# Fourteen filler stages on TensorE and a new stage order in a one-core decoder layer with four batch threads

## What was changed

TensorE gets a new stage `warm` in threads A and X. A `warm` stage multiplies the bf16 identity with four copies of itself side by side, twice, into a PSUM bank (128 x 512 each); nothing reads the result. Eleven stages of A write into the second bank of `psA`, and none of them runs for the first batch; three of X (before `s` 3, 9 and 15) write into the ring bank of the score that follows. Each waits first, as the code shows. `ring_free` gets one more wait, for the third score. All other stages are as before, and `SCHEDULE` has them in a new order. The list is cut where it holds only solve steps; of the old one, which stands above, the first line is shown.

```diff
     SCHEDULE = [
-        ("X", "norm", 0), ("X", "norm", 1), ("X", "ctx", 0), ("A", "norm", 0), ("R", "onT", 0), ("B", "u", 0),
...
+        ("X", "norm", 0), ("X", "norm", 1), ("X", "ctx", 0), ("R", "onT", 0), ("A", "norm", 0),
+        ("A", "norm", 1), ("A", "norm", 2), ("A", "h0", 0), ("A", "h0", 1), ("B", "u", 0), ("X", "kproj", 0),
+        ("A", "h0", 2), ("A", "h0", 3), ("X", "norm", 2), ("R", "proj", 0), ("X", "split", ("k", 0)),
+        ("B", "s", 0), ("B", "state", 0), ("X", "split", ("k", 1)), ("X", "vproj", 0), ("B", "u", 1),
+        ("A", "warm", (0, 1)), ("A", "warm", (0, 2)), ("A", "warm", (0, 3)), ("X", "h3T", 0), ("A", "h1T", 0),
+        ("B", "s", 1), ("R", "norm", 0), ("R", "norm", 1), ("X", "qproj", 0), ("B", "state", 1), ("B", "u", 2),
+        ("A", "warm", (1, 0)), ("A", "streams", 0), ("X", "split", ("q", 0)), ("B", "s", 2), ("B", "state", 2),
+        ("A", "streams", 1), ("R", "norm", 2), ("A", "qkv", 0), ("B", "u", 3), ("X", "split", ("q", 1)),
+        ("B", "s", 3), ("A", "qkv", 1), ("B", "state", 3), ("B", "u", 4), ("A", "keys", 0), ("B", "s", 4),
+        ("B", "own", 0), ("R", "h5T", 0), ("A", "gates", 0), ("B", "state", 4), ("A", "khat", 0),
+        ("A", "gates", 1), ("A", "gates", 2), ("A", "gates", 3), ("A", "gates", 4), ("A", "gates", 5),
+        ("B", "u", 5), ("A", "khat", 1), ("A", "khat", 2), ("A", "gates", 6), ("A", "decay", 0),
+        ("A", "warm", (2, 1)), ("A", "warm", (2, 3)), ("B", "s", 5), ("B", "state", 5), ("A", "warm", (2, 4)),
+        ("A", "kqT", 0), ("X", "bias", 0), ("R", "route", 0), ("B", "u", 6), ("A", "decay", 1),
+        ("R", "share", 0), ("A", "kqT", 1), ("B", "s", 6), ("B", "state", 6), ("A", "warm", (3, 0)),
+        ("A", "scores", 0), ("X", "s", 0), ("X", "s", 1), ("X", "s", 2), ("X", "warm", 3), ("X", "s", 3),
+        ("X", "s", 4), ("A", "scores", 1), ("X", "s", 5), ("X", "s", 6), ("X", "s", 7), ("B", "u", 7),
+        ("X", "nsplit", (0, 0)), ("X", "nsplit", (0, 1)), ("A", "scores", 2), ("X", "s", 8),
+        ("X", "nsplit", (0, 2)), ("A", "scores", 3), ("X", "nsplit", (0, 3)), ("X", "warm", 9), ("X", "s", 9),
+        ("B", "out", 0), ("A", "gC", 0), ("A", "solve", 0), ("X", "n", 0), ("X", "s", 10), ("A", "solve", 1),
+        ("A", "warm", (5, 0)), ("A", "warm", (5, 1)), ("B", "oT", 0), ("A", "warm", (5, 2)), ("X", "s", 11),
+        ("X", "s", 12), ("X", "s", 13), ("A", "solve", 2), ("X", "s", 14), ("X", "warm", 15), ("A", "solve", 3),
+        ("X", "s", 15), ("A", "solve", 4), ("X", "t", 0), ("X", "nsplit", (1, 0)), ("A", "solve", 5),
+        ("X", "nsplit", (1, 1)), ("A", "solve", 6), ("A", "solve", 7), ("A", "solve", 8), ("X", "t", 1),
+        ("X", "nsplit", (1, 2)), ("A", "solve", 9), ("X", "nsplit", (1, 3)), ("A", "solve", 10),
+        ("B", "proj", 0), ("X", "n", 1), ("X", "t", 2), ("X", "t", 3), ("B", "norm", 0), ("A", "solve", 11),
+        ("B", "norm", 1), ("A", "solve", 12), ("B", "norm", 2), ("B", "norm", 3), ("A", "solve", 13),
+        ("X", "t", 4), ("X", "pv", 0), ("X", "t", 5), ("X", "t", 6), ("X", "t", 7), ("X", "t", 8),
+        ("B", "h2T", 0), ("X", "pv", 1), ("X", "oT", 0), ("A", "solve", 14), ("A", "solve", 15), ("X", "t", 9),
+        ("X", "t", 10), ("B", "mlp", 0), ("A", "solve", 16), ("A", "hand", 0), ("A", "solve", 17),
...
+        ("A", "solve", 33), ("A", "solve", 34), ("B", "mlp", 1), ("A", "solve", 35), ("A", "solve", 36),
+        ("A", "solve", 37), ("A", "solve", 38), ("A", "solve", 39), ("A", "solve", 40), ("A", "solve", 41),
+        ("A", "solve", 42), ("A", "solve", 43), ("A", "solve", 44), ("X", "t", 11), ("A", "solve", 45),
+        ("A", "solve", 46), ("A", "solve", 47), ("A", "solve", 48), ("A", "solve", 49), ("A", "solve", 50),
+        ("A", "solve", 51), ("B", "mlp", 2), ("B", "mlp", 3), ("A", "solve", 52), ("A", "solve", 53),
+        ("A", "solve", 54), ("A", "solve", 55), ("A", "solve", 56), ("A", "solve", 57), ("X", "t", 12),
+        ("A", "solve", 58), ("A", "solve", 59), ("A", "solve", 60), ("X", "pv", 2), ("X", "t", 13),
+        ("A", "solve", 61), ("A", "solve", 62), ("X", "t", 14), ("A", "solve", 63), ("B", "mlp", 4),
+        ("X", "t", 15), ("B", "mlp", 5), ("X", "pv", 3), ("X", "oT", 1), ("A", "apply", 0), ("A", "apply", 1),
+        ("X", "on", 0), ("A", "turn", 0)]
     RING = ([("s", h) for h in range(H // 2 + 2)] + [("n", 0)] + [("s", h) for h in range(H // 2 + 2, H)]
             + [("t", 0), ("t", 1), ("n", 1)] + [("t", h) for h in range(2, H)])
     ring_banks = [psX[:, 0], psX[:, 1], psO[:, 0]]
@@ -1168,6 +1172,27 @@
                               gamE[:, n, hg * P:(hg + 1) * P], lastsel, start=True, stop=True)
             last.then_inc(gC_ps, 1)
 
+        def full_array(bank):
+
+            for _ in range(2):
+                mm(bank.rearrange("p (k t) -> p k t", t=P), ident16[:],
+                   ident16[:].unsqueeze(1).broadcast_to([P, NQ, P]), start=True, stop=True)
+
+        def a_warm(v, b, arg):
+
+            phase, k = arg
+            if first(v):
+                return
+            if phase == 0:
+                pe.wait_ge(wqT_sb, v - 1)
+            elif phase == 2:
+                pe.wait_ge(qkv_sb[NS - 1], v)
+            elif phase == 3:
+                pe.wait_ge(KQT_sb[NS - 1], v)
+            elif phase == 5:
+                pe.wait_ge(gC_sb, v)
+            full_array(psA[:, 1])
+
         def a_apply(v, b, n):
 
             pe.wait_ge(zeroed, 1)
@@ -1297,6 +1322,8 @@
             if at < 0:
                 for o in "qk":
                     pe.wait_ge(stacked[o], v * 16 * len(runs[o]))
+                if at == -1 and not first(v):
+                    pe.wait_ge(h5T_sb, v - 1)
                 return
             before, of = RING[at]
             if before == "s":
@@ -1313,6 +1340,11 @@
                 last = mm(ring_bank("s", h)[:, t * S:(t + 1) * S], stack["q"][:, h, t * P:(t + 1) * P],
                           stack["k"][:, h, :], start=True, stop=True)
             last.then_inc(s_ps, 1)
+
+        def x_warm(v, b, h):
+
+            ring_free(v, "s", h)
+            full_array(ring_bank("s", h))
 
         def x_n(v, b, half):
 
@@ -1383,6 +1415,7 @@
         pipeline(pe, {
             ("A", "h1T"): a_h1T, ("A", "qkv"): a_qkv, ("A", "kqT"): a_kqT, ("A", "scores"): a_scores,
             ("A", "gC"): a_gC, ("A", "apply"): a_apply, ("A", "turn"): a_turn,
+            ("A", "warm"): a_warm, ("X", "warm"): x_warm,
             ("B", "u"): b_u, ("B", "s"): b_s, ("B", "own"): b_own, ("B", "out"): b_out, ("B", "oT"): b_oT,
             ("B", "proj"): b_proj, ("B", "h2T"): b_h2T, ("B", "mlp"): b_mlp,
             ("X", "ctx"): x_ctx, ("X", "kproj"): x_kproj, ("X", "vproj"): x_vproj, ("X", "h3T"): x_h3T,
```

## The computation

```python
x = x + _L0_attn_ref(_layernorm(x, axis=-1), ...)      # gated delta rule, then GELU MLP
x = x + _L0_xattn_ref(_layernorm(x, axis=-1), ctx_768, ...)
x = x + _L0_ffn_ref(_layernorm(x, axis=-1), ...)       # top-k tokens per expert, scatter-add

# the delta rule, per token t (16 heads of 16):
Sst = Sst * g_t[..., None, None]
kS = jnp.einsum('bhk,bhkv->bhv', k_t, Sst)
Sst = Sst + b_t[..., None, None] * jnp.einsum('bhk,bhv->bhkv', k_t, v_t - kS)
o_t = jnp.einsum('bhk,bhkv->bhv', q_t, Sst)
```

## Where the time went without the edit

| | us |
|---|---|
| median of 3 executions | 2082.99 |
| lowest, highest | 2063.87, 2087.71 |
| the profiled execution | 2081.81 |
| its span, first to last instruction | 2080.0 |

### Its profile

How to read it: one execution, slowest core, us unless ns; L and a number is a source line. 1 busy time by engine, 2 the same in 40 slices (tenths; PEclk the granted TensorE clock), 3 DMA queues, 4 the chain that set the end, 5 groups by cost and what they waited for, 6 DMA issues and landing times. The chain is left out here.

```text
span 2080.0 us, 48725 instructions
## 1 busy us (share of the span) xinstructions
PE 1672.0 (80%) x20202; PEld 1184.9 (57%) x20202; DVE 1307.7 (63%) x3381; ACT 799.1 (38%) x1730; POOL 212.4 (10%) x221
## 2 busy tenths in 40 slices
PE   3367988888888898988898989898989785229996
PEld 2245665666566666666666666666666562115553
DVE  3576858585858585959585858585858432572211
ACT  2124544444444444444444444444444242002220
POOL 2010101010101010101000000000000000023542
PEclk7579788878887879888878887887888796559998
DMA  4003030303030303030303030303030302601321
GB/s 131 6 2 57 11 62 16 62 16 62 16 62 16 62 16 62 16 69 8 76 2 75 2 76 2 76 2 76 2 71 2 71 17 51 192 19 34 47 46 20
DMA packets 73762, 88.79 MB, mean 43 GB/s; under 512 B 12448, under 2 KB 66928, under 8 KB 69360
## 3 DMA queue, kind: packets, MB, share of 16 engines
q1 hardware_dynamic: 67296, 76.62, 16.6%
q0 software_dynamic: 6144, 8.52, 2.5%
q10 hardware_dynamic: 144, 0.88, 0.1%
HBM read 60.70 MB, written 25.30 MB: 41 GB/s over the span
## 5 line engine op out<-in xcount | busy, mean ns | idle before, releaser
L911 DVE TENSOR_TENSOR T<-T,tmp 128x30 f32<-128x30 f32 (+14 forms) x480 | 177.4, 370 | 14.5
L913 DVE TENSOR_TENSOR tmp<-A,T 128x30 f32<-128x30 f32 (+14 forms) x480 | 158.0, 329 | 13.0
L1205 PE MATMUL psB<-St,QgT 128*32 128x128 f32 x512 | 100.5, 331 | 39.3 <-DVE St L933 36.1
L1266 PE MATMUL psB<-w,gel 128*128 128x256 f32 x512 | 114.8, 382 | 13.3 <-ACT gel L653 13.3
L923 DVE TENSOR_TENSOR U<-U,psB 32x256 f32<-32x256 f32 x128 | 53.3, 416 | 113.9 <-PE psB L1208 113.2
L1006 DVE TENSOR_REDUCE nmax<-psX 128x2 f32<-128x512 f32 x176 | 116.2, 685 | 13.0 <-PE psX L1313 9.8
L495 POOL TENSOR_TENSOR bg<-gt,gam 128x32 f32<-128x32 f32 x16 | 4.0, 253 | 1107.0 <-DVE gam L876 1107.0
L1259 PE MATMUL psB<-oT,w 128*128 128x256 f32 x512 | 115.3, 384 | 0.7 <-ACT oT L644 0.7
L1266 PEld LDWEIGHTS psB<-w,gel 128*128 128x128 f32 x512 | 96.0, 190 | 30.4 <-ACT gel L653 17.9
L1630 DVE TENSOR_TENSOR y<-ps,bdn 128x256 f32<-128x256 f32 x32 | 13.5, 421 | 157.5 <-PE ps L1699 157.5
L1313 PE MATMUL psX<-k_stack,q_stack 128*128 128x256 bf16 x352 | 93.8, 386 | 20.0 <-DVE nmax L1006 10.4
(11 more groups left out here) (293 smaller groups left out, 3941.2 us busy)
## 6 DMA issues: line engine op xcount, KB each, us to landing
q_stack<-q_scratch SPq DMA_DIRECT2D x128, 128.0 KB, 5.1
k_stack<-k_scratch SPq DMA_DIRECT2D x32, 384.0 KB, 5.5
k_scratch<-k_parts SPq DMA_DIRECT2D x96, 64.0 KB
q_scratch<-q_parts SPq DMA_DIRECT2D x96, 64.0 KB
wdn<-in_L_ffn_W_down SPq DMA_DIRECT2D x8, 640.0 KB
token_table<-hx SPq DMA_DIRECT2D x16, 264.0 KB, 2.2
xt<-in_x SPq DMA_DIRECT2D x16, 256.0 KB, 4.1
k_stack<-k_scratch SPq DMA_DIRECT2D x16, 256.0 KB, 6.4
```

What stands on the lines that cost most here:

```text
L911: ca.note(TT(T[:, s + 1:C, 0:m], T[:, s + 1:C, 0:m], t3, ALU.subtract))
L913: ca.note(TT(t3, A[:, s + 1:C, s:s + 1].broadcast_to([P, n, m]), T[:, s:s + 1, 0:m].broadcast_to([P, n, m]), ALU.mult))
L1205: mm(psB[own, 1, n * D + hg * P:n * D + (hg + 1) * P], QgT[:, n, hg, own], St[:, hg, :], start=(n == 0 and hg == 0), stop=False)
L1266: last = mm(psB[:, 0, n * D:(n + 1) * D], gel[:, fc, n * P:(n + 1) * P], w2[:, fc, :], start=(fc == 0), stop=(fc == NF - 1))
```

## Timing with the edit

The kernel now needs 3.4% less time.

The changed kernel takes 2004.67 us (median of 4 executions, 2002.23 to 2014.78), the kernel before 2080.45 us (4 executions): ratio 0.9656, 95% interval 0.9588 to 0.9724 (estimated over all executions; the quotient of the two medians, 0.9636, lies in the interval). The forecast was 2005 us. A second set of 6 executions gave 0.9667 (0.9639 to 0.9695). The profiled execution took 2002.32 us, its span 2000.5 us.

The account below looks back on a forecast made before the run. TensorE at a lowered clock (35 us of a 103.1 us turn low) was taken as the bound, VectorE as the other. Products +2.0, clock -5.1, order -2.5: -5.6 us a turn, 14 turns -78, forecast 2005 us, range 1930 to 2095.

Parts of the forecast that it names:

- The order: Before the gates' transpose: s 5, state 5 and bias move ahead of routing into VectorE's waits, -2.5 us a turn.
- The routing wait: VectorE's 2.10 us wait for the routing product before the gates' transpose would be gone.
- The products: 28 added products a turn, nine or ten of 14 stages hidden in waits, the rest on the path: +2.0 us.
- in the score ring, where TensorE idles: X stages and the three around the output transposes stand where TensorE idles 1.27 and 1.16 of 6.8 us, awaiting minima.
- Their own wait for the copy of gC: The `warm` stages around the output transposes wait for ScalarE's copy of gC; taken as 0.
- The clock: Half of the 35 us a turn at the low clock comes back, at 0.3 us per us: -5.1 us.
- The output projection ahead of s 0: On TensorE it now delays the turn's first recurrence step, covered by VectorE's other work: 0, bound +1.99 us.
- What the engine does, more than how busy it is: In the turn cut at clock changes, TensorE's kind of work precedes each change, more than its busy share.
- Full-array work: The added 128 x 128 products bring whole-array work to stretches with almost none, giving clock back.
- rival 1: The clock holds nearly throughout: -10.9 us a turn, 1930 us; chance 0.17.
- Rival 2: The products don't lift the clock and their +2.5 us eats the order's -2.5: 2083 us; chance 0.19.
- Rival 3: Products run at the low clock ahead of kqT, scores and minima: +2.5 us a turn, 2118 us; chance 0.14.

Follow-up runs that it names:

- the order alone: Changed kernel with all 14 `warm` stages taken out, against the kernel before: 2030.94 us, 0.979.
- without phase 5: Changed kernel without the three `warm` stages around the output transposes, against the kernel before: 1993.94 us, 0.9605; run again, 1992.97 us, 0.9579.
- the flat kernel: Changed kernel with products on 32 rows and 128 columns, still 512 streamed columns, against the kernel before: 2092.75 us, 1.0062.
- narrow products: Changed kernel with products on 128 rows and 32 columns, still 512 streamed columns, against the kernel before: 2017.08 us, 0.9714.
- in the old order: Kernel before with the 14 `warm` stages put into its old list: 2090.07 us, 1.0052; without the three around the output transposes 2080.95 us, 0.9998.
- two groups: Changed kernel without the four `warm` stages before the keys: 2024.29 us, 0.9724; without the four between keys and first chunk scores: 2033.14 us, 0.9779; against the kernel before.

## Review

### Why the prediction was right, and where not

**The total and the direction** were right: 2005 forecast, 2004.67 measured, -5.6 us a turn forecast, -5.2 in the traces. That the total came so close is luck, as the terms show.

**The order** was -2.5 us a turn, from work moved into VectorE's waits. The routing wait went as said, and it went by the order: 31.6 us over the 14 turns before, 1.9 with the order alone. The order alone brought 0.021 x 2080 = 44 us, 3.1 a turn. What the step left out is that the order by itself gave back 13 us of lost clock a turn. At the forecast's own price of 0.3 that would be more than the whole 3.1, so how much of it is moved work and how much is the clock stays open.

**The products** were +2.0 us with nine or ten of the 14 stages in waits. The step that failed is that phase 5 stands "in the score ring, where TensorE idles" waiting for minima. In the new order VectorE waits there for TensorE. Its waits for scores were 1.5 us over the 14 turns before, 29.0 with the order alone, 36.1 in the changed kernel and 13.2 without phase 5, and those three stages cost 0.9667 - 0.9579 or 18 us, 1.3 a turn. Their own wait for the copy of gC was nothing, as taken: 0.6 us in the whole execution.

**The clock** was -5.1 us: half of 35 us, at 0.3 us per us. The price was near (0.37 between the changed and the flat kernel), the amount was not: 25 of 35 us came back, 13 of them by the order. At 0.37 those 25 are 9 us a turn, an estimate, more than the whole gain of 5.2, so the other two terms together would have cost some 4 us where the forecast had -0.5. The two errors cancelled. What is measured without such a price is products and clock together on top of the order: -3.1 forecast, (0.979 - 0.9656) x 2080 = 28 us or -2.0 a turn measured.

**The output projection ahead of s 0** was taken as 0. The first dSm starts 7.0 us after the turn's start (860.60 - 853.65), where it took 4.7 (899.37 - 894.71). VectorE now waits for the projection itself, 1.12 us in that turn (859.39) and 16.3 us over the 14 turns, where it was 1.9; with the order alone it is 16.3 as well. So the 0 was too low, and the products are not the reason. The first stretch is 0.9 us a turn longer, but an extra recurrence step lies in it too, so the projection's share of that stays open.

**What holds the clock.** "What the engine does, more than how busy it is" is shown by the flat and narrow products for what keeps the clock up. "Full-array work", as I put it, is not needed. What starts a fall is not settled. Each fall in the turns shown comes behind small products and idle time together: TensorE idled 2.0 of 3.8 us before the first and 1.27 of 6.8 us before the second; in the changed kernel both come at a burst of 128 products of 32 x 32, with a gap of 1.26 us behind the first burst (883.22) and of 1.71 us within the second (905.72). No run takes the two apart.

**Rivals.** The turn never reached the 92 us of rival 1. Rival 2 said that the products don't lift the clock; they did, in the old order too, and there it gained no time. Its page rule, the Trainium skill's "TensorE: Matmul & The Clock Gate", section "HAM oscillation — how this bites in real kernels", ties the fall to idle gaps. There are such gaps, of 1.26 and 1.71 us, at the two falls that are left; but from khat to A the flat products leave TensorE no more idle than the narrow ones, 2.9 and 3.3 us a turn, and don't hold the clock as they do, so gaps alone don't explain it. Rival 3's sign, 35 us or more lost a turn, did not come (10 us), but its mechanism is what phase 5 shows: products at the low clock ahead of the minima.

### What to carry to other kernels

Filler on TensorE paid here where the clock would otherwise have fallen and the engine had time to spare, and it cost where another engine was waiting for what stood behind it. Try each group by taking it out: here two groups were worth about 12 and 23 us, and one cost 18. Test the reordering and the filler apart before adding their gains up, since each may depend on the other. And cut the turn into stretches before comparing a mean clock: two opposite changes can leave the mean where it was.

### What was not expected of the hardware

Products of the same duration in the same places left 1.9 us a turn at the low clock between the keys and A with 128 rows and 32 columns, and 6.4 us with 32 rows and 128 columns; without any it was 9.9. And products in the old order raised the clock from 0.83 to 0.88 without any gain in time.
